# One prologue for both layers: token rows first, weight parts made by two engines, graph weights prepared ahead of the recurrence

## The chip, the cores and the metric

One core of a Trainium2 chip. The metric is device time in microseconds for one execution of the whole program; the kernel before takes 6686.61 us (median of 3 runs, 6685.62 to 6687.15).

## The reference

Input x is (8, 1024, 512) in float32. Two layers follow each other, each with a layer norm and relu ahead and a residual around it:

```
h = relu(layernorm(x))
# layer 0: a recurrence over 1024 tokens, memory m of (8, 512)
for t: u = gelu([h_t, m] @ W1.T + b1); p = u @ W2.T + b2
       g = sigmoid(p);  m = m * (1 - g) + p * g;  y_t = m
x = x + y
h = relu(layernorm(x))
# layer 1: graph attention per sequence
z_l = h @ W_lang.T;  z_g = h @ W_grav.T;  v = h @ W_V.T
A_l = relu(cosine(z_l, z_l)) off the diagonal
A_g = exp(-|z_g - z_g'|^2 / (2 sigma^2)) off the diagonal
K = w_l * rownorm(A_l * adj) + (1 - w_l) * rownorm(A_g * adj)
x = x + (K @ v) @ W_O.T
```

adj, a (1024, 1024) matrix, serves as W1 (hidden by token and memory halves) and as the mask of layer 1.

## The kernel before, in words

The program is written engine by engine, with semaphores set by hand; the order of each engine's work is the order of the code. It has three blocks, and all engines meet between them.

**Block 1, weights of layer 0** (line 127 on). Matrix products run on float16 pairs: each weight matrix is transposed, scaled by a power of two and split in a high part and a low part (what the high part leaves). SyncE loads adj, W2 and the biases. VectorE takes the maximum of each (lines 182, 185), GpSimd reduces it across partitions (line 155), VectorE makes the scales out of exponent bits (lines 192 to 198). `jobs` lists 24 jobs: 8 for W1's token half (`w1t`), 8 for its memory half (`w1m`), 8 for W2. For each, TensorE makes four 128x128 transposes into one of eight PSUM banks (line 169), VectorE writes the high part (line 211) and then the low part (line 213).

**Block 2, layer 0** (line 216 on). A chunk is 64 tokens of 8 sequences. SyncE loads the rows of a chunk (`xa`, four loads of 256 KB); VectorE normalises them (lines 445 to 463); TensorE transposes (line 576); ScalarE makes the tokens' high part with relu (line 328), VectorE their low part (line 480). For chunk 0 TensorE multiplies all tokens by `w1t` (line 662), eight output blocks `m` of 12 matmuls with 512 columns, and VectorE adds the bias (line 496). Then chunk 1 is normalised and transposed too, ScalarE copies the first bias slots (`slots_written`, line 337), and the recurrence begins: 1,024 steps in a loop whose body holds two chunks. In each step TensorE multiplies memory and hidden values (line 566), VectorE and ScalarE work in turn, and GpSimd copies the new memory into `hist` (line 312). The work on later chunks is placed between steps.

**Block 3, layer 1** (line 686 on). SyncE loads W_lang, W_grav, W_V and W_O into the tiles that later hold rows (`raw`, line 779), adj as the mask, two scalars. TensorE transposes three of the four matrices (line 1151), VectorE takes the maxima (line 914), splits W_lang and W_grav as above (lines 932, 934), copies W_O's transpose (line 941); TensorE multiplies W_V by it in float32 (line 1158), and the product is scaled and split too (line 943 on). When the matrices have been transposed, SyncE loads the first sequence's rows in one load of 2 MB (line 787, semaphore `xl_in`); VectorE masks adj's diagonal, makes the constants (lines 950 to 957), then normalises the rows (lines 962 to 976). TensorE transposes them (line 1168), ScalarE and VectorE make `hT`'s two parts (lines 824, 982). A loop over 8 sequences follows: projections (line 1138, evicted by ScalarE at 835 and 837), similarities, kernel rows, output. The next sequence's rows are loaded at line 797 and normalised inside the loop.

Of the kernel before, what the change touches and what calls it, by code (L numbers as in the profile page):

```python
# [13 lines left out]
P = 128  # L14
# [46 lines left out]
def build(nc, x, adj, b1, W2, b2, W_lang, W_grav, W_V, W_O, gate_logit, log_sigma, out):  # L61
    ctx = ExitStack()
    with ctx:
# [12 lines left out]
        ones = sb(ctx, "ones", [P, P])  # L76

# [46 lines left out]
        dve_link = sem("dve_link")  # L124


        with ExitStack() as tmp:
            adj_sb = sb(tmp, "adj_sb", [P, KH, H])
            w2_sb = sb(tmp, "w2_sb", [P, KD, H])
            wmax = sb(tmp, "wmax", [P, 2])  # L130

            jobs = ([("w1t", k, m) for k in range(KD) for m in (0, 4)]
                    + [("w1m", k, m) for k in range(KD) for m in (0, 4)]
                    + [("w2", k, 0) for k in range(KH)])
            block = tmp.enter_context(nc.Block())

            @block.sync
            def _(sp):
                sp.dma_start(adj_sb[:, :, :], adj.rearrange("(m p) k -> p m k", p=P)).then_inc(adj_in, 16)
                sp.dma_start(w2_sb[:, :, :], W2.rearrange("(m p) k -> p m k", p=P)).then_inc(w2_in, 16)  # L140
                with nc.allow_non_contiguous_dma(reason="1536 words, once"):
                    sp.dma_start(b1c[:, :], b1.rearrange("(m p) -> p m", p=P)).then_inc(bias_in, 16)
                    sp.dma_start(b2c[:, :], b2.rearrange("(m p) -> p m", p=P)).then_inc(bias_in, 16)

            @block.gpsimd
            def _(pool):
                pool.memset(ident[:, :], 0.0).then_inc(const_set, 1)
                pool.memset(ones[:, :], 1.0).then_inc(const_set, 1)
                pool.wait_ge(const_set, 2)
                pool.affine_select(ident[:, :], ident[:, :], [[-1, P]], ALU.not_equal, 1.0, base=0,  # L150
                                   channel_multiplier=1).then_inc(const_ready, 1)
                pool.affine_select(off_diag[:, :], ones[:, :], [[-1, P]], ALU.not_equal, 0.0, base=0,
                                   channel_multiplier=1).then_inc(const_ready, 1)
                pool.wait_ge(wmax_ready, 2)
                pool.partition_all_reduce(TWO_W, wmax[:, :], P, bass.bass_isa.ReduceOp.absmax).then_inc(wmax_all, 1)

            @block.tensor
            def _(pe):
                pe.wait_ge(const_ready, 2)
                pe.wait_ge(adj_in, 16)  # L160
                for n, (what, k, m) in enumerate(jobs):
                    if what == "w2" and k == 0:
                        pe.wait_ge(w2_in, 16)
                    if n >= 8:
                        pe.wait_ge(wt_done, n - 7)
                    for i in range(4):
                        src = w2_sb[:, i, k * P:(k + 1) * P] if what == "w2" else \
                            adj_sb[:, m + i, (k + KD * (what == "w1m")) * P:(k + 1 + KD * (what == "w1m")) * P]
                        last = nc.tensor.transpose(bank[n % 8][:, i * P:(i + 1) * P], src, ident[:, :])
                    last.then_inc(wt_ps_ready, 1)  # L170

            @block.vector
            def _(dve):
                n_link = [0]

                def link(ins):
                    n_link[0] += 1
# [38 lines left out]
        with ExitStack() as tmp:  # L216
# [98 lines left out]
            def _(act):  # L315
# [14 lines left out]
                for n in range(2):  # L330
                    if n:
                        act.wait_ge(fill_begun, 2 * FK)
# [972 lines left out]
```

## Time and profile before

| | |
|---|---|
| median of 3 runs | 6686.61 us |
| the profiled execution: its time, its span | 6687.23 us, 6685.5 us |
| TensorE busy (matmuls) | 6175.3 us, 92% |
| VectorE busy | 4767.4 us, 71% |
| ScalarE busy | 2625.0 us, 39% |
| GpSimd busy | 232.0 us, 3% |
| mean granted clock of TensorE | 0.67 of full speed |
| moved by DMA | 143.33 MB, 21 GB/s on average |

The page lists per engine the time in which it executed something, which says nothing on who waits for whom. For that the timeline lists instructions in order of their start; in brackets stands how long the engine had been idle, and what released it. The times above belong to one execution of the program, the profiled one; the median is that of three others.

### The profile page before, as it was taken

What the parts mean: (1) busy time and instruction counts of PE and PEld (TensorE: products, weight loads), DVE (VectorE), ACT (ScalarE), POOL (GpSimd) and SP (SyncE); (2) the same over time, 40 slices, a digit from 0 to 9 for tenths busy, and PEclk for the clock granted to TensorE, in tenths of its full rate; (3) what the DMA queues carried; (4) which work ended last, traced back from release to release, by engine and by line L of the source; (5) the groups of instructions that cost most, each with busy time, mean ns of one, the idle gap of its engine ahead of it and who ended that gap; (6) DMA issues with size and microseconds to landing.
All of it is one profiled execution on the core that took longest, in us unless ns stands there. A gap on an engine that the chain in (4) does not pass through costs nothing. (4 is left out here: it accounts for less than half of the span.)

```text
span 6685.5 us, 348101 instructions
## 1 busy us (share of the span) xinstructions
PE 6175.3 (92%) x146092; PEld 4989.1 (75%) x146092; DVE 4767.4 (71%) x26672; ACT 2625.0 (39%) x11278; POOL 232.0 (3%) x1036
## 2 busy tenths in 40 slices
PE   5999999999999999999999999999996999999999
PEld 4888888888888888888888888888884555555555
DVE  6777777777777777777777777777775666556666
ACT  1444444444444444444444444444442333333333
POOL 0000000000000000000000000000000000000000
PEclk6656565555556555655555555655566999999999
DMA  2000000000000000000000000000002101010111
GB/s 67 10 17 10 17 20 11 17 11 17 10 20 10 17 10 17 10 17 20 11 17 10 17 10 20 10 17 10 17 10 72 32 33 36 33 36 26 39 39 35
DMA packets 65454, 143.33 MB, mean 21 GB/s; under 512 B 7440, under 2 KB 7440, under 8 KB 63888
## 3 DMA queue, kind: packets, MB, share of 16 engines
q1 hardware_dynamic: 63888, 120.88, 5.8%
q8 instruction: 1175, 19.25, 1.2%
q14 instruction: 391, 3.20, 0.2%
HBM read 87.04 MB, written 33.82 MB: 18 GB/s over the span
## 5 line engine op out<-in xcount | busy, mean ns | idle before, releaser
L566 PEld LDWEIGHTS psum<-mem,w1m_hi 128*128 128x128 f16 x32768 | 1821.9, 103 | 467.6 <-DVE mem L404 438.1
L566 PE MATMUL psum<-mem,w1m_hi 128*128 128x24 bf16 x32768 | 1930.0, 181 | 204.8 <-DVE mem L404 178.4
L566 PEld LDWEIGHTS psum<-hid,w2t_hi 128*128 128x128 f16 x32768 | 1836.3, 103 | 349.6 <-DVE hid L514 341.9
L566 PE MATMUL psum<-hid,w2t_hi 128*128 128x24 bf16 x32768 | 1970.3, 181 | 104.1 <-DVE hid L514 41.3
L566 PE MATMUL psum<-hid,w2t_lo 128*128 128x24 bf16 x32768 | 1950.0, 180 | 0.2 <-issue 0.2
L566 PE MATMUL psum<-mem,w1m_lo 128*128 128x24 bf16 x32768 | 1909.2, 180 | 0.0
L566 PEld LDWEIGHTS psum<-hid,w2t_lo 128*128 128x128 f16 x32768 | 1859.8, 104 | 0.3 <-issue 0.3
L566 PEld LDWEIGHTS psum<-mem,w1m_lo 128*128 128x128 f16 x32768 | 1835.6, 103 | 0.0
L344 ACT ACTIVATE hid<-pre_sum 128x16 f32<-128x16 f32 x4096 | 805.1, 216 | 1045.3 <-DVE pre_sum L507 1023.7
L507 DVE TENSOR_REDUCE pre_sum<-psum 128x16 f32<-128x64 f32 x4096 | 816.4, 223 | 485.9 <-PE psum L566 482.8
L514 DVE TENSOR_TENSOR hid<-hid 128x16 f32<-128x16 f32 x8192 | 954.7, 171 | 0.0
L364 ACT ACTIVATE factors<-prod 128x16 f32<-128x16 f32 x2048 | 457.9, 224 | 1135.3 <-DVE prod L373 1005.3
L373 DVE TENSOR_REDUCE prod<-psum 128x16 f32<-128x64 f32 x2048 | 451.4, 220 | 497.0 <-PE psum L566 484.0
L367 ACT ACTIVATE mem<-new 128x16 f32<-128x16 f32 x2048 | 457.2, 223 | 666.7 <-DVE new L380 666.7
L380 DVE TENSOR_TENSOR_SCAN new<-factors,addends 128x48 f32<-128x48 f32 x2048 | 528.4, 258 | 129.9 <-ACT factors L364 2.1
L585 PE MATMUL psum<-tok_lo,w1t_hi 128*128 128x128 f16 x2056 | 617.8, 301 | 0.0
L585 PE MATMUL psum<-tok_hi,w1t_lo 128*128 128x128 f16 x2056 | 616.3, 300 | 0.0
L585 PE MATMUL psum<-tok_hi,w1t_hi 128*128 128x128 f16 x2056 | 535.7, 261 | 1.0 <-DVE pre L496 1.0
L398 DVE TENSOR_TENSOR mem<-new 128x16 f32<-128x16 f32 x2048 | 371.5, 181 | 71.1
L387 DVE TENSOR_TENSOR addends<-prod,new 128x32 f32<-128x32 f32 x2048 | 394.9, 193 | 35.2
L312 POOL COPY hist<-new 128x32 f32 x1024 | 227.9, 223 | 4782.8 <-DVE addends L544 4782.8
L404 DVE TENSOR_TENSOR mem<-mem 128x16 f32<-128x16 f32 x2048 | 348.7, 170 | 35.5
(212 smaller groups left out, 7111.5 us busy)
## 6 DMA issues: line engine op xcount, KB each, us to landing
xa<-in_x SPq DMA_DIRECT2D x72, 256.0 KB, 4.2
rows_l<-x SPq DMA_DIRECT2D x9, 2048.0 KB, 9.8
xc<-in_x SPq DMA_DIRECT2D x68, 256.0 KB, 3.5
x<-xo SPq DMA_DIRECT2D x65, 256.0 KB, 2.9
xr<-x SPq DMA_DIRECT2D x64, 256.0 KB, 2.7
out<-o SPq DMA_DIRECT2D x64, 256.0 KB, 2.1
adj_sb<-in_adj SPq DMA_DIRECT2D x1, 4096.0 KB, 13.2
adj_m<-in_adj SPq DMA_DIRECT2D x1, 4096.0 KB, 22.0
```

The costliest lines, as they stand in the source:

```text
L344: nc.scalar.activation(hid[:, GT * g:GT * g + GT, 0, :], pre_sum[:, GT * g:GT * g + GT, :], ACT.Gelu, scale=inv_s12).then_inc(gelu_ready[g ...
L364: nc.scalar.activation(factors[:, 2 * h:2 * h + 2, :, 1], prod[:, 2 * h:2 * h + 2, :], ACT.Tanh, scale=half_inv_s2).then_inc(operands_read ...
L367: nc.scalar.activation(mem[:, 2 * h:2 * h + 2, 0, :], new[:, 2 * h:2 * h + 2, :, NEW], ACT.Copy).then_inc(mem_ready[h], 1)
L373: nc.vector.tensor_reduce(prod[:, 2 * h:2 * h + 2, :], p_ps[h].rearrange("p m s b -> p m b s"), AX.X, ALU.add).then_inc(psum_read[h], 1)
L380: nc.vector.tensor_tensor_scan(flat(new, k), flat(factors, k), flat(addends, k), 0.0, ALU.mult, ALU.add).then_inc(mem_new[h], 1)
L387: nc.vector.tensor_tensor(addends[:, k, :, 0:2], prod[:, k, :].unsqueeze(3).to_broadcast([P, 2, B, 2]), new[:, k, :, NEW].unsqueeze(3).to_ ...
L398: nc.vector.tensor_tensor(mem[:, k, 1, :], new[:, k, :, NEW], new_hi[:, k, :], ALU.subtract).then_inc(mem_r1[h], 1)
L404: nc.vector.tensor_tensor(mem[:, k, 2, :], mem[:, k, 1, :], mem_hi[:, k, 1, :], ALU.subtract).then_inc(mem_ready[h], 1)
L507: nc.vector.tensor_reduce(pre_sum[:, GT * g:GT * g + GT, :], y_ps[g].rearrange("p m s b -> p m b s"), AX.X, ALU.add).then_inc(ysum_ready[g ...
L514: nc.vector.tensor_tensor(hid[:, k, i + 1, :], hid[:, k, i, :], hid_hi[:, k, i, :], ALU.subtract).then_inc((hid_r1, hid_ready)[i][g], 1)
L566: last = nc.tensor.matmul(banks[m // per][:, at:at + W], w[i][:, k, m * P:(m + 1) * P], parts[:, k, :, :], start=first and m % per == 0 an ...
L585: last = nc.tensor.matmul(bank[6][:, half * FW + at:half * FW + at + FW // 2], w1t[w][:, k, m * P:(m + 1) * P], x[i][:, k, half * FW + at: ...
```

## The change

- Blocks 1 and 2 become one. The row loads of chunk 0 are issued ahead of adj and W2; its rows are normalised, transposed and split first.
- The scales of W1 and W2 are made apart, each with its own reduction on GpSimd.
- In every weight job ScalarE now writes the high part (from a scaled copy) and VectorE the low part. Four banks serve the jobs (0, 1, 6, 7), so a job's transposes wait for the low part four jobs before. The first 8 jobs run ahead of the token products, two of the other 16 behind each output block `m`. ScalarE instead of VectorE adds the bias to the products. The normalisation of chunk 1 is cut into pieces between VectorE's low parts.
- W_lang, W_grav, W_V and W_O are loaded here, into `hist`, `xo`, `xc` and a tile of its own, and their 12 jobs, the product of W_V and W_O and its split stand behind the tokens of chunk 1, ahead of the recurrence. `wT` and the scales live through the whole program.
- Block 3 begins with the rows of sequence 0, and constants follow behind the rows' work. The rows of a sequence come in 8 loads of 256 KB with a semaphore each, in the loop as well.

The diff, cut to its core:

```diff
@@ SyncE, blocks 1 and 2
-                for first in range(2):
-                    sp.wait_ge(x_used, first * JT)
-                    for j in range(JT):
-                        sp.dma_start(xa[:, j, :], rows(x, first, j)).then_inc(x_in, 16)
+                for j in range(JT):
+                    sp.dma_start(xa[:, j, :], rows(x, 0, j)).then_inc(x_in, 16)
+                sp.dma_start(adj_sb[:, :, :], adj.rearrange("(m p) k -> p m k", p=P)).then_inc(adj_in, 16)
+                sp.dma_start(w2_sb, W2.rearrange("(m p) k -> p m k", p=P)).then_inc(w2_in, 16)
...
+                sp.wait_ge(x_used, JT)
+                for j in range(JT):
+                    sp.dma_start(xa[:, j, :], rows(x, 1, j)).then_inc(x_in, 16)
+                for n, w in enumerate((W_lang, W_grav, W_V, W_O)):
+                    sp.dma_start(raw[n], w.rearrange("(m p) k -> p m k", p=P)).then_inc(raw_in, 16)
+                sp.wait_ge(wt_done, VO)
+                sp.wait_ge(vo_ps, KD)
@@ ScalarE
+                def high_part(n):
+
+                    (hi, lo), scale = job_parts(n)
+                    act.wait_ge(wt_ps_ready, n + 1)
+                    nc.scalar.activation(hi, job_bank(n), ACT.Copy, scale=scale).then_inc(wt_hi_done, 1)
+
+                for k in range(KD):
+                    take_tokens(0, k, tok[0], bank[2 + k])
+                act.wait_ge(scale_set, 1)
+                for n in range(TOKEN_JOBS):
+                    high_part(n)
+                act.wait_ge(scale_set, 2)
                 act.reg_load(half_inv_s2, HALF_INV_S2[0:1, :].bitcast(I32))
...
+                for m in range(KH):
+                    act.wait_ge(pre_ps_ready, m + 1)
+                    nc.scalar.activation(pre[:, 0, m, :], bank[2 + m % 4], ACT.Identity, bias=b1c[:, m:m + 1],
+                                         scale=s2).then_inc(pre_ready, 1)
+                    high_part(TOKEN_JOBS + 2 * m)
+                    high_part(TOKEN_JOBS + 2 * m + 1)
+                for k in range(KD):
+                    take_tokens(1, k, tok[1], bank[2 + k])
+                act.wait_ge(scale_set, 3)
+                for n in range(JOBS, LATE):
+                    high_part(n)
+                act.wait_ge(scale_set, 4)
...
+                act.wait_ge(wt_done, VO + KD)
@@ VectorE
+                def low_part(n):
+
+                    (hi, lo), scale = job_parts(n)
+                    dve.wait_ge(wt_hi_done, n + 1 if n < VO else n - KD + 1)
+                    nc.vector.scalar_tensor_tensor(lo, job_bank(n), scale, hi, ALU.mult, ALU.subtract).then_inc(wt_done, 1)
...
+                pieces = norm_pieces(1)
+                for n in range(TOKEN_JOBS, JOBS):
+                    low_part(n)
+                    if n - TOKEN_JOBS < len(pieces):
+                        pieces[n - TOKEN_JOBS]()
@@ TensorE
+                def job(n):
+
+                    what, k, m = jobs[n]
+                    if n >= 4:
+                        pe.wait_ge(wt_done, n - 3)
...
+                    last.then_inc(wt_ps_ready, 1)
...
+                    if m == 4:
+                        pe.wait_ge(w2_in, 16)
+                    job(TOKEN_JOBS + 2 * m)
+                    job(TOKEN_JOBS + 2 * m + 1)
@@ block 3
-                for n, w in enumerate((W_lang, W_grav, W_V, W_O)):
-                    sp.dma_start(raw[n], w.rearrange("(m p) k -> p m k", p=P)).then_inc(w_in, 16)
+                for j in range(NT):
+                    sp.dma_start(rows_l[:, j, :], seq[0][:, j, :]).then_inc(xl_in[j], 16)
...
-                            sp.dma_start(rows_l[:, :, :], seq[bass.ds(nxt, 1), :, :, :]).then_inc(xl_in, 16)
+                            for j in range(NT):
+                                sp.dma_start(rows_l[:, j, :], seq[bass.ds(nxt, 1), :, j, :]).then_inc(xl_in[j], 16)
```

How instructions move shows best in their order on an engine. ScalarE ahead of the recurrence, before (`table` is a dummy that loads the function table, `scl` holds the scales, `tok` the tokens' parts, `pre` the token products):

```order
L321 ACT_TABLE_LOAD
L321 ACTIVATE table<-mem 128x1
L322 TENSOR_LOAD scl
L323 TENSOR_LOAD scl
L324 TENSOR_LOAD scl
L328 ACTIVATE tok_hi<-psum 128x512 [waits tok_ps_ready] x4
L328 ACTIVATE tok_hi<-psum 128x512 [waits tok_ps_ready,fill_begun]
L328 ACTIVATE tok_hi<-psum 128x512 [waits tok_ps_ready] x3
L337 ACTIVATE psum<-pre 128x4x2x8 [waits tok_ready,pre_ready]
```

With the change:

```order
L288 ACT_TABLE_LOAD
L288 ACTIVATE table<-mem 128x1 [waits preset]
L292 ACTIVATE tok_hi<-psum 128x512 [waits tok_ps_ready] x4
L298 ACTIVATE w1t_hi<-psum,scl 128x512 [waits wt_ps_ready,scale_set]
L298 ACTIVATE w1t_hi<-psum,scl 128x512 [waits wt_ps_ready] x7
L306 TENSOR_LOAD scl [waits scale_set]
L307 TENSOR_LOAD scl
L308 TENSOR_LOAD scl
L311 ACTIVATE pre<-psum,b1c 128x512 [waits pre_ps_ready]
L298 ACTIVATE w1m_hi<-psum,scl 128x512 [waits wt_ps_ready] x2
L311 ACTIVATE pre<-psum,b1c 128x512 [waits pre_ps_ready]
L298 ACTIVATE w1m_hi<-psum,scl 128x512 [waits wt_ps_ready] x2
```

Eight high parts of `w1t` and, behind the register loads, a product's eviction and two more high parts per output block now stand on ScalarE.

VectorE between the first tokens and the second part of the jobs, with the change (`wmax` is the maximum per partition, `chain` orders small operations):

```order
L469 SCALAR_TENSOR_TENSOR tok_lo<-psum,tok_hi 128x512 [waits tok_hi_ready] x4
L495 TENSOR_REDUCE wmax<-adj_sb 128x1 [waits adj_in]
L489 TENSOR_SCALAR scl<-scl 128x1 [waits wmax_all]
L490 TENSOR_SCALAR scl<-scl 128x1 [waits chain]
L491 TENSOR_SCALAR scl<-scl 128x1 [waits chain]
L492 TENSOR_SCALAR scl<-scl 128x1 [waits chain]
L484 SCALAR_TENSOR_TENSOR w1t_lo<-psum,scl,w1t_hi 128x512 [waits chain,wt_hi_done]
L484 SCALAR_TENSOR_TENSOR w1t_lo<-psum,scl,w1t_hi 128x512 [waits wt_hi_done] x7
L495 TENSOR_REDUCE wmax<-pre 128x1 [waits w2_in]
```

Before, the maximum over adj was VectorE's first instruction of the program, and each low part followed a high part of its own.

VectorE at the start of block 3, before:

```order
L914 TENSOR_REDUCE g_wmax<-rows_l 128x1 [waits w_in]
L914 TENSOR_REDUCE g_wmax<-rows_l 128x1
L919 TENSOR_TENSOR adj_m<-adj_m,off_diag 128x128 [waits adjm_in]
L919 TENSOR_TENSOR adj_m<-adj_m,off_diag 128x128 x7
L921 TENSOR_SCALAR gate<-gate 128x1 [waits gexp]
L922 RECIPROCAL gate<-gate 128x1 [waits glink]
```

With the change:

```order
L972 BN_STATS g_stats<-rows_l 128x6 [waits xl_in_0]
L972 BN_STATS g_stats<-rows_l 128x6 [waits xl_in_1]
L972 BN_STATS g_stats<-rows_l 128x6 [waits xl_in_2]
L972 BN_STATS g_stats<-rows_l 128x6 [waits xl_in_3]
L972 BN_STATS g_stats<-rows_l 128x6 [waits xl_in_4]
L972 BN_STATS g_stats<-rows_l 128x6 [waits xl_in_5]
L972 BN_STATS g_stats<-rows_l 128x6 [waits xl_in_6]
L972 BN_STATS g_stats<-rows_l 128x6 [waits xl_in_7]
L977 MEMSET g_nrm 128x8 [waits vlink]
L979 BN_AGGR g_mv<-g_stats 128x2 x8
L982 TENSOR_SCALAR g_nrm<-g_mv 128x8 [waits vlink]
L43 TENSOR_SCALAR g_nrm<-g_nrm 128x8 [waits vlink]
```

The rows' statistics come first and wait for one load each; maxima, splits and copies of weights are gone from here.

## Rows read from the trace of the kernel before

**Rows 1.** Timeline, GpSimd in the recurrence: start, duration, engine, line, [idle before].

```profile
746.86 0.22 POOL L312 COPY hist<-new 128x32 f32 x1 [7.25 <-DVE addends L544]
...
5077.68 0.22 POOL L312 COPY hist<-new 128x32 f32 x1 [4.60 <-DVE addends L544]
```

**Rows 2.** Timeline of block 1.

```profile
0.82 0.47 SPq L139 DMA_DIRECT2D adj_sb<-in_adj  x1
...
12.89 0.28 POOL L150 TENSOR_SCALAR_AFFINE_SELECT ident<-ident 128x128 f32<-128x128 f32 x1 [11.73 <-issue]
...
14.09 8.69 DVE L182 TENSOR_REDUCE wmax<-adj_sb 128x1 f32<-128x8192 f32 x1 [14.09 <-DMA adj_sb<-in_adj]
...
27.64 0.17 DVE L192 TENSOR_SCALAR scl<-scl 128x2 int32<-128x2 int32 x1 [0.54 <-POOL scl L155]
...
31.16 0.75 DVE L213 SCALAR_TENSOR_TENSOR w1t_lo<-psum,scl,w1t_hi 128x512 f16<-128x512 f32 x1
31.82 0.74 DVE L211 TENSOR_SCALAR w1t_hi<-psum,scl 128x512 f16<-128x512 f32 x1
...
33.41 1.11 PE L169 MATMUL psum<-ident,adj_sb 128*128 128x128 f32 x4 [0.33 <-DVE w1t_lo L213]
```

**Rows 3.** Timeline of block 2 ahead of the recurrence.

```profile
65.40 17.07 SPq L278 DMA_DIRECT2D xa<-in_x  x8
...
72.16 2.47 DVE L445 BATCH_NORM_STATS2 stats<-xa 128x6 f32<-128x512 f32 x4 [5.38 <-DMA xa<-in_x]
...
78.06 1.92 DVE L463 TENSOR_SCALAR xn<-xa,mv,nrm 128x512 f32<-128x512 f32 x4
...
81.18 0.60 ACT L328 ACTIVATE tok_hi<-psum 128x512 f16<-128x512 f32 x1 [14.05 <-PE psum L576]
...
84.37 0.69 DVE L480 SCALAR_TENSOR_TENSOR tok_lo<-psum,tok_hi 128x512 f16<-128x512 f32 x1 [0.16 <-ACT tok_hi L328]
...
121.13 0.23 ACT L337 ACTIVATE psum<-pre 128x64 f32<-128x64 f32 x1 [0.82 <-DVE tok_lo L480]
```

**Rows 4.** Timeline of block 3, graph weights.

```profile
5083.39 0.38 SPq L779 DMA_DIRECT2D rows_l<-in_L_gnn_W_lang  x1
...
5097.43 4.48 DVE L914 TENSOR_REDUCE g_wmax<-rows_l 128x1 f32<-128x2048 f32 x2 [17.46 <-DMA rows_g<-in_L_gnn_W_O]
...
5123.49 2.47 DVE L941 COPY v_hi<-psum 128x512 f32<-128x512 f32 x4
...
5126.02 15.66 PE L1158 MATMUL psum<-v_hi,rows_g 128*128 128x512 f32 x32 [7.05 <-DVE v_hi L941]
...
5141.72 2.29 DVE L943 TENSOR_REDUCE g_wmax<-psum 128x1 f32<-128x2048 f32 x1 [15.75 <-PE psum L1158]
```

**Rows 5.** Timeline of block 3, the first rows.

```profile
5152.47 4.85 DVE L962 BATCH_NORM_STATS2 g_stats<-rows_l 128x6 f32<-128x512 f32 x8
...
5161.12 3.74 DVE L976 TENSOR_SCALAR rows_l<-rows_l,g_mv,g_nrm 128x512 f32<-128x512 f32 x8
...
5163.18 5.72 PE L1168 MATMUL psum<-ident,rows_l 128*128 128x128 f32 x32 [21.50 <-DVE rows_l L976]
...
5191.00 0.17 DVE L1000 TENSOR_SCALAR ss<-ss 128x8 f32<-128x8 f32 x1 [20.42 <-ACT psum L837]
```

**Rows 6.** Timeline of the graph loop, ScalarE, two evictions in a row of v.

```profile
5222.93 0.60 ACT L842 ACTIVATE v_hi<-psum 128x512 f16<-128x512 f32 x1 [1.99 <-PE psum L1138]
...
5226.39 0.60 ACT L842 ACTIVATE v_hi<-psum 128x512 f16<-128x512 f32 x1 [1.89 <-PE psum L1138]
```

**Rows 7.** Windows: stretch, length, busy (instructions) per engine, granted clock, DMA.

```profile
core 0: us, PE busy (x) PEld busy (x) DVE busy (x) ACT busy (x) POOL busy (x), PEclk, DMA share, GB/s
...
85.00:88.00 3.00, 2.88 (x8) 1.01 (x8) 0.06 (x1) 0.00 (x0) 0.00 (x0) 0.52 1.05 273
88.00:107.00 19.00, 19.00 (x90) 8.62 (x88) 5.67 (x7) 0.00 (x0) 0.00 (x0) 1.00 0.08 19
```

**Rows 8.** Part 6 of the page, DMA issues: count, size, time from issue to landing.

```profile
xa<-in_x SPq DMA_DIRECT2D x72, 256.0 KB, 4.2
rows_l<-x SPq DMA_DIRECT2D x9, 2048.0 KB, 9.8
```

More of the change, by code:

```diff
@@ L216, in build @@
+        scale_set, raw_in, vo_ps = sem("scale_set"), sem("raw_in"), sem("vo_ps")
+        preset = sem("preset")
         with ExitStack() as tmp:
@@ L652, in step @@
                     turned(1)
+                def job(n):
+                    what, k, m = jobs[n]
+                    if n >= 4:
+                        pe.wait_ge(wt_done, n - 3)
+                    for i in range(4):
+                        if what in ("w1t", "w1m"):
+                            at = (k + KD * (what == "w1m")) * P
+                            src = adj_sb[:, m + i, at:at + P]
+                        elif what == "w2":
+                            src = w2_sb[:, i, k * P:(k + 1) * P]
+                        else:
+                            src = raw[{"lang": 0, "grav": 1, "wo": 3}[what]][:, i, k * P:(k + 1) * P]
+                        last = nc.tensor.transpose(job_bank(n)[:, i * P:(i + 1) * P], src, ident[:, :])
+                    last.then_inc(wt_ps_ready, 1)
+                pe.wait_ge(const_ready, 2)
                 give_tokens(0)
+                pe.wait_ge(adj_in, 16)
+                for n in range(TOKEN_JOBS):
+                    job(n)
                 pe.wait_ge(tok_ready, KD)
+                pe.wait_ge(wt_done, TOKEN_JOBS)
                 for m in range(KH):
@@ L665, in _ @@
                     last.then_inc(pre_ps_ready, 1)
-                pe.wait_ge(bias_slot, KD)
+                    if m == 4:
+                        pe.wait_ge(w2_in, 16)
+                    job(TOKEN_JOBS + 2 * m)
+                    job(TOKEN_JOBS + 2 * m + 1)
                 pe.wait_ge(pre_ready, KH)
+                give_tokens(1)
+                pe.wait_ge(raw_in, 64)
+                for n in range(JOBS, VO):
+                    job(n)
+                pe.wait_ge(wt_done, VO)
+                pe.wait_ge(tok_ready, 2 * KD)
+                for m in range(KD):
+                    for k in range(KD):
+                        last = nc.tensor.matmul(bank[2 + m][:, :], raw[2][:, k, m * P:(m + 1) * P], woT[:, k, :],
+                                                start=k == 0, stop=k == KD - 1)
+                    last.then_inc(vo_ps, 1)
                 for t in range(CH - FK, CH):
```

345 lines of the change are left out of this document (144 added, 201 removed).

## The prediction

> **What bounds the kernel now.** The page came first: its table gives TensorE as busy nearly all the time, but at a granted clock of 0.67 on average, and for most of the span 1,024 steps of a recurrence follow one another. GpSimd's copy marks each step: 4.60 us of idleness and a copy of 0.22 us, 4.82 us [rows 1]. Nothing of a step's work is edited. Then I read, in order of time, the two stretches where the recurrence is not running. Ahead of it, 121.13 us pass until the first bias slots are written [rows 3]. Behind it, from the graph layer's first load at 5083.39 to the end of its first row transposes, 5163.18 + 5.72 = 5168.90, 85.51 us pass before it can project [rows 4, 5]. In both VectorE works almost alone: a weight job takes it a high and a low part, which shows on TensorE as 0.33 us of waiting and 1.11 us of transposes, 1.44 us a job [rows 2]. So the change is worth what it takes out of those two stretches, less what it puts in; I work both out in absolute times.
>
> **The prologue, step by step.** *Rows first.* SyncE issues the four row loads at 0.82 us, where adj is issued now [rows 2]. From the issue at 65.40 to the first statistics is 6.76 us, and to the last low part of the tokens (84.37 + 0.69) 19.66 us [rows 3]; the statistics, four scalings, sixteen transposes and four splits are the same instructions in the same order. Hence 0.82 + 19.66 = 20.5 us. The transposes now also wait for the identity matrix, which GpSimd has at 12.89 + 0.28 = 13.2 us [rows 2]. The scaled rows are there at 0.82 + (79.98 - 65.40) = 15.4, so it hides, by 2 us. adj was there at 14.09 [rows 2]; issued four loads later, some 3 us, it is there at about 17, under the row work, by 3.5 us.
>
> *Scale of W1.* The maximum over adj is 8.69 us, GpSimd's reduction adds 0.54 us of waiting, four exponent operations 0.2 us each [rows 2]: scale set at 30.5 us.
>
> *Eight jobs of W1's token half.* ScalarE has never made a high part from a weight job. The nearest row is its eviction of a 128x512 bank to float16, 0.60 us [rows 3]; VectorE's low part is 0.75 us, or 0.66 to the next start where it does not wait [rows 2]. A bank's round is transposes 1.11, 0.60, 0.75 and some 0.15 for handing over, 2.6 us, over four banks 0.65 us. The bounds per job are 0.65 and today's 1.44. I take 0.72, near the lower, because the two operations are on two engines and write different tiles. First high part 0.65, eight low parts 5.8: 37.0 us.
>
> *Token products with sixteen more jobs between them.* TensorE does twelve 512-column matmuls and eight transposes per output block. The graph loop has the same mixture, with a period of 5226.39 - 5222.93 = 3.46 us [rows 6]. Eight of them are 27.7 us. The first matmuls ran at the low level, eight in 3 us, then 90 in 19 us at clock 1.00 [rows 7]: 8 x (0.375 - 0.211) = 1.3 us more. In the meantime VectorE needs 4.48 + 0.54 us for W2's maximum (as many elements as the graph layer's two, [rows 4]) and eight small operations of 0.2 us, so the second scale is there at 43.6 us. ScalarE then loads three registers, evicts the first product and makes a high part; its low part is there at about 48, when TensorE, two blocks on, wants the bank. I give 1.0 us for that. Sum: 37.0 + 27.7 + 1.3 + 1.0 = 67.0 us. What the register loads cost shows nowhere: today they lie in ScalarE's 14.05 us ahead of its first token eviction [rows 3]. 0 and 14.05 us are the bounds; with some 2 us of slack they add 0 to 12. I take 0, near which the empty stretch around them points. In this stretch VectorE has two low parts and two small pieces per block, 2.7 us of 3.46, which hides the second normalisation. If TensorE were faster than that, VectorE would be late next.
>
> *Second tokens* from the scalings' end 79.98 to 85.06, 5.1 us [rows 3]: 72.1. *Two maxima* of graph weights 4.48, GpSimd and exponents 1.35: 77.9. *Eight jobs and four copies* 0.65 + 5.8 + 2.47: 86.8. *W_V times W_O*, 16 matmuls in float32, 15.66 us: 102.5. *Maximum* 2.29, GpSimd and exponents 1.35: 106.1 [rows 4]. *Last four jobs* 0.65 + 2.9: 109.7, slots 0.1 later: **109.8 against 121.13, 11.3 us won**, although some 38 us of graph-layer work have moved in. The raw weights land long before 72 us: 4 MB took 14.0 us from issue to use (5083.39 to 5097.43) [rows 4]. GpSimd's clearing of the history moves behind its fourth reduction, still ahead of the first step's sums.
>
> **The graph layer.** Eight loads of 256 KB replace the waiting for 4 MB of weights, the jobs, the product and the constants, 5097.43 to 5152.47 [rows 4, 5]. A load of this size landed in 4.2 us at the median [rows 8], and four issued together were usable after 6.76 us [rows 3]. Eight issues at some 0.6 us put the last 4.2 us after the first; it lands at 8.5 to 11 us. I take 9.5, since the 2 MB load took 9.8 [rows 8]. One statistic remains (0.68), then 3.80 from the last statistic's end to the first scaling, 2.06 until TensorE starts, 5.72 for its transposes [rows 5]. 9.5 + 0.7 + 3.8 + 2.1 + 5.7 = 21.8 against 85.51: **63.7 us won**. The low level at the first projections would cost 1.3 us more, as above; TensorE idled 21.50 us before these transposes already [rows 5], so I take 0. ScalarE's two exponentials and their table load now stand between its last row eviction and the first projection's; if the two scalars are late (they have 6 MB ahead of them instead of 8), four banks of projections still cover it. VectorE's mask, gate and constants, a few us of small operations, go into 20.42 us of idleness [rows 5]. In the loop SyncE issues seven loads more per sequence; they stand behind the last transposes of the projections, and the rows are first read a row block later: nothing.
>
> The Trainium skill, DMA: Bandwidth & Descriptors, section Bandwidth, speaks against the eight loads: it advises batching to 1 MiB or more. By its fit of about 2.0 us plus bytes over 436 GB/s, my estimate is 2.6 us for one load alone, or 21 us for eight strictly in turn against 6.8 for one of 2 MB.
>
> **Sum.** 11.3 + 63.7 = 75.0 us off the profiled execution's 6687.23 gives 6612.2. The median of the runs is 0.6 us below that execution: **6612 us**, rounded. The forecast's own bounds are -5 (jobs at 0.65, rows at 8.5 us, hand-overs hidden) and +16 (register loads 12, rows at 11 us, low level 1.3, the rest rounding).
>
> **Rivals.** *One: the split does not overlap.* High and low part take turns as now, 1.44 us instead of 0.72, for the 20 jobs that stand alone: +14.4, 6626 us. For: four banks, not eight. Against: in the tokens' eviction both engines overlap. *Two: TensorE stays at the low level through the token products*, with a wait ahead of them and transposes between. For: it began them at 0.52 [rows 7]. Price: its matmuls of 0.21 us and transposes of (3.46 - 2.53) / 8 = 0.12 take twice as long, 3.5 us per block, for 7 blocks +24, 6636 us. Against: the same mixture in the graph loop runs in 3.46. *Three: the eight loads land one after another*, 4.2 us each, 34 us instead of 9.5: +24, 6636 us. Against: four took 6.76 and not 17. The page's batching rule, named above, would work through this. *Four, slower than before: the recurrence's instruction supply.* The loop's code moves. A return to its top already costs 7.25 us of GpSimd's idleness instead of 4.60 [rows 1]. If supply falls behind inside the loop as well, all is lost from 75.0 / 1024 = 0.073 us a step; 0.1 us a step gives 6612 + 102 = 6714 us. For: only the returns. Against: the loop's instructions are the same. *Five: nothing is won ahead of the recurrence*, through a hand-over I don't see: 6612 + 11 = 6623 us.
>
> **How the numbers follow.** Chances: forecast 0.62, one 0.09, two 0.07, three 0.06, four 0.02, five 0.14. The range 6603 to 6630 us reaches 4 us past the forecast's lower bound and takes in its upper one and cases one and five, 0.85; two, three and four are out. A measurement can tell 0.2%, 13 us; all but case four win more: faster 0.97, same 0.01, slower 0.02.
>
> **What would show it.** Last token low part at 20.5 us with adj's maximum right behind it; ScalarE and VectorE interleaved at 0.7 us a job; token products 3.5 us apart at clock 1.00; the float32 product begun near 87 us; first slots at 110. The first projection 21.8 us after the graph layer's first load. Steps of 4.82 us. It is wrong if the slots come after 118 us, if the projection comes later than 28 us, or if the mean step moves by 0.01 us, 10 us in all.

## The result, and the profile after

The changed kernel takes 6626.32 us, the median of 4 runs (6623.35 to 6631.27), beside 6686.11 us (6685.22 to 6687.15) for the kernel before in the same comparison: a ratio of 0.9912, 95% interval 0.9896 to 0.9927. That is 59.8 us won; the forecast was 74 or 75. The profiled execution took 6623.35 us with a span of 6621.6 us, 63.9 us less than before's 6685.5. The trace divides this as follows (between the starts of the rows that are named; each of the 1,024 steps of the recurrence is marked by one copy on GpSimd):

| stretch | before | after | forecast |
|---|---|---|---|
| start to the first copy of the bias slots | 121.13 | 107.47 | 109.8 |
| from there to GpSimd's first copy | 6.50 | 6.48 | same |
| first to last copy (recurrence) | 4950.05 | 4966.43 | same |
| last copy to the graph layer's first load | 5.71 | 5.71 | same |
| first load to the first projection | 85.45 | 21.31 | 21.8 |
| the rest | 1516.66 | 1514.2 | same |

Two stretches gave what was asked of them and a little more. The recurrence, of whose steps nothing was edited, took 16.4 us back.

Timeline of the kernel after, ahead of the recurrence (start, duration, queue or engine, line, operation, [idle before <- releaser]):

```profile
0.81 2.60 SPq L221 DMA_DIRECT2D xa<-in_x  x4
...
8.25 2.47 DVE L434 BATCH_NORM_STATS2 stats<-xa 128x6 f32<-128x512 f32 x4 [6.41 <-DMA xa<-in_x]
8.76 0.28 POOL L263 TENSOR_SCALAR_AFFINE_SELECT ident<-ident 128x128 f32<-128x128 f32 x1 [7.60 <-issue]
...
20.52 0.69 DVE L469 SCALAR_TENSOR_TENSOR tok_lo<-psum,tok_hi 128x512 f16<-128x512 f32 x1 [0.16 <-ACT tok_hi L292]
21.13 8.68 DVE L495 TENSOR_REDUCE wmax<-adj_sb 128x1 f32<-128x8192 f32 x1
...
31.92 5.99 DVE L484 SCALAR_TENSOR_TENSOR w1t_lo<-psum,scl,w1t_hi 128x512 f16<-128x512 f32 x8 [0.81 <-ACT w1t_hi L298]
...
37.82 4.41 DVE L495 TENSOR_REDUCE wmax<-pre 128x1 f32<-128x4096 f32 x1
38.05 0.59 PE L736 MATMUL psum<-tok_hi,w1t_hi 128*128 128x512 f16 x1 [1.65 <-DVE w1t_lo L484]
...
45.54 0.69 ACT L311 ACTIVATE pre<-psum,b1c 128x512 f32<-128x512 f32 x1 [8.41 <-issue]
...
52.67 0.69 ACT L311 ACTIVATE pre<-psum,b1c 128x512 f32<-128x512 f32 x1 [1.62 <-PE psum L736]
56.13 0.69 ACT L311 ACTIVATE pre<-psum,b1c 128x512 f32<-128x512 f32 x1 [1.62 <-PE psum L736]
...
86.36 14.00 PE L754 MATMUL psum<-adj_sb,xc 128*128 128x512 f32 x32 [1.73 <-DVE adj_sb L542]
...
100.40 2.29 DVE L495 TENSOR_REDUCE g_wmax<-psum 128x1 f32<-128x2048 f32 x1 [13.20 <-PE psum L754]
...
107.47 0.23 ACT L326 ACTIVATE psum<-pre 128x64 f32<-128x64 f32 x1 [1.06 <-DVE wT_vo_lo L484]
```

Against [rows 2, 3]: the eight low parts fill VectorE without a gap, 0.75 us each, where a job took 1.44. The product evictions at 52.67 and 56.13 are 3.46 us apart, as in the graph loop [rows 6]. ScalarE's idleness ahead of 45.54 is put down to "issue", its register loads.

Windows of the same trace (length, busy time and count of TensorE, its weight loads, VectorE, ScalarE, GpSimd; granted clock, DMA share, GB/s):

```profile
38.00:41.00 3.00, 2.95 (x8) 1.02 (x9) 3.00 (x1) 0.00 (x0) 0.00 (x0) 0.50 0.29 109
46.00:67.00 21.00, 21.00 (x125) 12.70 (x124) 16.10 (x42) 12.80 (x22) 0.00 (x0) 1.00 0.00 0
```

The products begin at the low level for some 3 us (granted 0.50, 1.2 GHz, behind 1.65 us of idleness) and then have the high one, 1.00 (2.4 GHz), through transposes and all.

Timeline of the graph layer's beginning, after:

```profile
5086.09 3.99 SPq L859 DMA_DIRECT2D rows_l<-x  x8
...
5092.99 2.68 DVE L972 BATCH_NORM_STATS2 g_stats<-rows_l 128x6 f32<-128x512 f32 x4 [0.97 <-DMA rows_l<-x]
...
5099.48 3.74 DVE L986 TENSOR_SCALAR rows_l<-rows_l,g_mv,g_nrm 128x512 f32<-128x512 f32 x8
5101.45 5.85 PEld L1183 LDWEIGHTS psum<-ident,rows_l 128*128 128x128 f32 x32 [20.07 <-DVE rows_l L986]
...
5107.40 0.39 PE L1170 MATMUL psum<-wT_grav_hi,hT_hi 128*128 128x512 f16 x1
```

The weights of [rows 4] are gone, the statistics end at 5095.67, 9.58 us after the first load.

**Where 16.4 us went.** GpSimd and TensorE in the timeline of the kernel after, at the first return to the top of the loop:

```profile
725.76 0.22 POOL L279 COPY hist<-new 128x32 f32 x1 [4.60 <-DVE addends L598]
...
728.07 0.20 PE L620 MATMUL psum<-mem,w1m_hi 128*128 128x24 bf16 x1 [3.60 <-issue]
...
731.39 0.20 PE L620 MATMUL psum<-mem,w1m_lo 128*128 128x24 bf16 x1 [2.64 <-issue]
...
736.77 0.22 POOL L279 COPY hist<-new 128x32 f32 x1 [10.79 <-DVE addends L598]
```

An ordinary step is as it was, 4.82 us. But the first step after a return now has 10.79 us of idleness where it had 7.25 [rows 1]. There are seven returns: before they took 7.45 to 8.22 us each, 54.1 in all; after, 9.93 to 11.01, 73.1 in all, so +19.1 us, while the other 1,016 steps together got 2.7 us shorter (mean 4.819 to 4.816). TensorE is "released by issue" twice: the profile shows no semaphore and no data that it waits for, it has no instruction. In the kernel before it did so once per return:

```profile
740.97 0.20 PE L566 MATMUL psum<-mem,w1m_hi 128*128 128x24 bf16 x1 [2.87 <-issue]
```

The view of TensorE's waits over the recurrence, 130 to 5060 us (what it waited for, us in total, times, longest), says the same of all seven returns; first before, then after:

```profile
PE psum L566 <- issue: 21.9, 10, 3.4
PE psum L620 <- issue: 39.7, 14, 3.7
```

So does the page's group for the low products, whose 16.2 us are the seven second stalls (after; 0.0 before):

```profile
L620 PE MATMUL psum<-mem,w1m_lo 128*128 128x24 bf16 x32768 | 1909.9, 180 | 16.2 <-issue 16.2
```

The rest of the 19.1 us is mostly the first stalls: the seven records of the branch itself are 2.1 us longer in sum (27.3 against 25.2). Counting TensorE's records (matmul, weight load, register operation) in the trace, the second stall comes 39 records after the first, at every return. And the page counts the packets in which instructions are fetched (packets, MB, share; before, then after):

```profile
q8 instruction: 1175, 19.25, 1.2%
q8 instruction: 1182, 19.37, 1.2%
```

19.37 MB in 1,182 packets are 16.4 KB each. TensorE ran 295,065 recorded instructions; 1,182 packets of 256 would be 302,592, a little more; that waits without a record and instructions fetched past a branch make up the difference is argued and not counted. Each packet has its time in the trace. At the first return the branch begins at 723.79, a packet of this queue starts at 724.86 and takes 1.50 us, and TensorE has instructions again at 727.90; the next packet starts at 728.65 and takes 1.42, and the second stall ends at 731.4. At all seven returns the second packet starts 3.1 to 4.0 us behind the first, and in the kernel before 3.1 to 3.6. So I had a theory: the loop's first instruction lies wherever the code ahead of it ends, the fetch brings a block of 256, and the 165 records that the prologue has more of on TensorE had moved it to 39 ahead of a block's end, less than the next packet needs.

### The profile page after: what moved, and what is told of

Its sections match the earlier page's. It is cut to its first block and busy times, and to the rows that moved or that the text cites. A ratio compares the mean times of both kernels' runs of the same rounds, so it can differ in the third digit from the quotient of the medians.

```text
span 6621.6 us, 348278 instructions
## 1 busy us (share of the span) xinstructions
PE 6157.5 (93%) x146092; PEld 4979.8 (75%) x146092; DVE 4735.4 (72%) x26632; ACT 2650.5 (40%) x11322; POOL 233.0 (4%) x1037
## 3 DMA queue, kind: packets, MB, share of 16 engines
q8 instruction: 1182, 19.37, 1.2%
## 5 line engine op out<-in xcount | busy, mean ns | idle before, releaser
L620 PE MATMUL psum<-mem,w1m_lo 128*128 128x24 bf16 x32768 | 1909.9, 180 | 16.2 <-issue 16.2
```

What stands on the lines that cost most here:

```text
L620: last = nc.tensor.matmul(banks[m // per][:, at:at + W], w[i][:, k, m * P:(m + 1) * P], parts[:, k, :, :], start=first and m % per == 0 an ...
```

## Experiments

Two theories stood against each other: **instruction supply**, as just told, and **the data** (weights in other tiles, graph weights held through the recurrence, other neighbours of the loads). Code can be moved without touching data: by increments of a semaphore that nobody waits for, at the start of TensorE's program, where it is idle until 16 us.

```diff
+                for n in range(44):
+                    pe.sem_inc(padding, 1)
                 pe.wait_ge(const_ready, 2)
```

**44 increments in the changed kernel.** 

> The changed kernel with 44 one-count semaphore increments more at the start of TensorE's program, where TensorE waits for the identity matrix. Theory (instruction supply): the seven returns of the recurrence's loop grew from 7.7 to 10.4 us because the loop's first instruction came to lie where only 39 of its instructions are fetched before a second fetch; 44 instructions further on the second stall (2.2 to 2.8 us each) is gone, the returns take 7.5 to 7.8 us, their sum falls by 18 to 19.5 us and the kernel takes 6604 to 6609 us. Rival (the data: the weights' new places, the loads of the following rows or the graph layer's weights held through the recurrence): nothing about the returns changes, 6622 to 6628 us.

Measured: returns of 7.38 to 7.96 us, 53.7 in all, 19.4 less; no second stall. 1,176 packets. The slots came at 108.99, 1.5 us later, which is not the increments' doing: the rows had landed 1.1 us later (first statistics after 7.5 us of idleness, not 6.4), and the other kernels with 38 to 44 increments have the slots between 106.30 and 108.59. Median 6612.13 us (6603.74 to 6620.47), ratio to before 0.989 (0.9873 to 0.9906). The data theory falls: no data moved.

The time is some 3 us above what was expected, and the trace has two things in the graph layer, whose loop over the sequences has seven returns as well. First, the 44 increments moved that loop too. In the changed kernel no second stall above 0.3 us follows its returns; now there is one at each, 17 records behind the first, of 0.9 to 1.7 us, 9.2 us in sum. One of them:

```profile
5657.09 0.39 PE L1173 MATMUL psum<-wT_grav_hi,hT_lo 128*128 128x512 f16 x1 [1.49 <-issue]
```

Second, a sequence takes longer the more of it TensorE spends at its low level. Windows from return to return (columns as above), of three sequences of the kernel in which VectorE makes the high parts too (below; it has no such stalls):

```profile
5502.71:5689.39 186.68, 177.54 (x1002) 98.61 (x1000) 118.61 (x288) 63.17 (x119) 0.00 (x0) 1.00 0.11 35
5689.39:5877.76 188.37, 179.24 (x1002) 99.07 (x1000) 118.72 (x288) 63.16 (x119) 0.00 (x0) 0.99 0.10 35
5877.76:6067.82 190.06, 180.93 (x1002) 99.52 (x1000) 118.72 (x288) 63.18 (x119) 0.00 (x0) 0.98 0.11 34
```

and two of the kernel with 44 increments:

```profile
5462.31:5649.94 187.63, 177.72 (x1002) 98.58 (x1000) 118.65 (x288) 63.03 (x119) 0.00 (x0) 1.00 0.10 35
6028.31:6219.76 191.45, 181.18 (x1003) 99.44 (x1001) 118.94 (x288) 63.02 (x119) 0.00 (x0) 0.98 0.10 34
```

With the clock at 1.00, 0.99 and 0.98 a sequence takes 186.7, 188.4 and 190.1 us, and the second stall adds 0.9 to 1.4 us at the same clock. So the increments won 19.4 us in one loop and lost up to 9.2 in the next, and the clock, at 1.00 in three of the seven sequences between two returns here and in none of the changed kernel's, hid part of the loss. With 38 and 39 increments, below, the graph loop has such stalls too, of 0.7 and 1.0 us at most.

**165 increments in the kernel before**, the same edit there. 

> The kernel before with 165 such increments at the start of TensorE's program, where it waits for the adjacency matrix; this puts its loop where the changed kernel has its own. Instruction supply: each return has a second stall, 39 records after the first, returns of 9.9 to 11.0 us, sum 16 to 21 us more, 6702 to 6707 us, prologue unchanged at 121.1 us. Rival (the data): 6685 to 6688 us, returns of 7.7 us.

Measured: 6705.90 us (6703.09 to 6708.27, 9 runs) against 6686.85, ratio 1.0028 (1.0018 to 1.0038), in a kernel that computes what it did, instruction for instruction. TensorE and GpSimd in its timeline at the first return:

```profile
739.70 0.20 PE L569 MATMUL psum<-mem,w1m_hi 128*128 128x24 bf16 x1 [2.87 <-issue]
...
742.88 0.20 PE L569 MATMUL psum<-mem,w1m_lo 128*128 128x24 bf16 x1 [2.56 <-issue]
...
748.31 0.23 POOL L315 COPY hist<-new 128x32 f32 x1 [9.97 <-DVE addends L547]
```

Returns of 10.07 to 10.68, 72.0 in all. The second stall came 35 records behind the first and not 39: the two prologues would have to differ by four instructions that leave no record; which ones is not known. The slots came at 119.88, so the increments cost nothing here, where TensorE waits for adj. This fault is the changed kernel's, made in the old one. 1,183 packets.

**140 increments in the changed kernel.** 

> The changed kernel with 140 increments. If the second fetch starts with the first and ends some 2.75 to 3.3 us after it, and 155 instructions of the loop (2.1 us of matmuls) lie ahead of it, a second stall of 0.6 to 1.3 us is left, 155 records after the first: returns of 8.2 to 9.0 us, 6610 to 6616 us. If any second block costs its whole 2.5 us, as with 39 left: 6622 to 6628 us. Under the rival (the data) also 6622 to 6628 us, but with the stall still after 39 records.

Measured: 6615.73 us (6613.43 to 6619.78), returns of 7.76 to 9.34, 57.5 in all. In five of the seven returns a short stall of 0.38 to 0.95 us stood 155 records behind the first, which is 39 - 140 + 256; in two none above 0.35 us. So the period of 256 is shown, and that the work ahead of the block's end covers the next fetch: the first 155 records take 2.7 us where nothing stalls them (kernel with 44 increments), and what was left of 3 us or somewhat more was waited for. The slots were copied at 113.88, 6.4 us later: TensorE's first transposes start at 22.40 instead of 16.21 us, released by "issue", so the increments are not free where there are many. Without that loss the time would lie below the range; four of the seven returns were cheaper than the 8.2 us expected at least.

**38 and 39 increments in the changed kernel.** If the block explanation is exact, a single instruction decides.

> The changed kernel with 38 increments at the start of TensorE's program. By 39 records between the two stalls of the changed kernel, one instruction of the loop is left ahead of the second fetch: a second stall of 2.7 to 3.4 us one record after the first, returns of 9.9 to 11.2 us (73 to 77 us in all seven), the kernel 18 to 23 us above that with 39 increments. If what counts is only roughly how far the loop has been moved, this kernel and the next are the same within 5 us.

> The changed kernel with 39 increments, one more than the run beside it. The loop's first instruction is now the first of a fetch: no second stall, returns of 7.4 to 8.0 us (52 to 56 us in all), as with 44 increments; 6604 to 6614 us.

Measured: 6628.25 us (6625.26 to 6632.13) with 38, 6609.11 us (6599.84 to 6613.44) with 39: 19 us for one increment. TensorE's and GpSimd's timeline at the first return, with 38:

```profile
729.28 0.20 PE L621 MATMUL psum<-mem,w1m_hi 128*128 128x24 bf16 x1 [5.76 <-issue]
...
735.16 0.22 POOL L280 COPY hist<-new 128x32 f32 x1 [10.14 <-DVE addends L599]
```

and with 39:

```profile
729.14 0.20 PE L621 MATMUL psum<-mem,w1m_hi 128*128 128x24 bf16 x1 [2.92 <-issue]
...
735.02 0.22 POOL L280 COPY hist<-new 128x32 f32 x1 [7.29 <-DVE addends L599]
```

With 38 the two stalls lie one record apart (the record between them is a register operation, so the row of the matmul shows them as one, 5.76 us). What the records gave in all these kernels, in microseconds (where there is no second stall, the first column is worked out from the others and the 256):

```
                 records ahead   first stall   second stall   7 returns  packets
                 of 2nd fetch
before           200 (35 + 165)  3.08 - 3.59   none           54.1       1175
before + 165     35              3.02 - 3.55   2.57 - 3.01    72.0       1183
after            39              3.27 - 3.95   2.24 - 2.82    73.1       1182
after + 38       1               3.03 - 3.50   2.85 - 3.72    75.9       1183
after + 39       256             3.11 - 3.47   none           54.0       1179
after + 44       251             3.00 - 3.57   none           53.7       1176
after + 140      155             3.09 - 4.55   0 - 0.95       57.5       1177
```

The second stall plus the time of the records ahead of it (39 take 0.6 us, 155 take 2.7, 200 take 3.3) is 2.7 to 3.8 us: the next block comes that long after the first, as the packets' starts say too, 3.1 to 4.0 us apart. The packets do not rise by one for each second stall: there are 1,179 with 39 increments and 1,183 with 38.

The Trainium skill, Runtime: NRT & Kernel Launch, section Instruction fetch mechanics, says that instructions come in 16 KiB blocks of 256, fetched one after another ahead of use, and that a taken branch to a block that is not held stops the engine until that block is fetched. The trace agrees: 16.4 KB a packet, 3.0 to 4.6 us for the branch, and the runs add that the block behind the target is waited for too, when the target lies near its block's end.

**Four chunks in a pass instead of two**, with 44 increments; the same two lines on ScalarE, VectorE and TensorE.

```diff
-                with pe.Fori(0, NCH // 2) as pair:
-                    for a in range(2):
+                with pe.Fori(0, NCH // 4) as quad:
+                    for pair, a in ((quad * 2 + n // 2, n % 2) for n in range(4)):
```

> The changed kernel with 44 increments, and four chunks in a pass of the loop on ScalarE, VectorE and TensorE in place of two: 3 returns in place of 7. If a return's price is the fetch after the branch, three dear steps of about 7.7 us are left, and four others fall to the 4.82 us of an ordinary step: 11 to 12 us less than with 44 increments alone, 6592 to 6598 us. If what makes those steps dear belongs to the chunk (its loads, its stores, the rows given back) and not to the branch, seven dear steps stay and the time is that of the 44 increments, 6604 to 6609 us.

Measured: 6600.93 us (6598.10 to 6601.40). Three dear steps, of 8.54, 8.11 and 8.32 us; the steps at which the other four returns had been are ordinary. So the price belongs to the branch and not to the chunk. Each of the three is 0.6 us dearer than those of the two-chunk loop (first stall 3.72 to 4.13 us), and the time is 3 us above the range. With the longer stall goes a packet that starts 0.0 to 0.4 us behind the branch, ahead of the target's own at 1.0 us; the target's then takes 1.7 to 1.9 us, where with 44 increments alone no packet starts within 1.4 us ahead of the branch and the target's takes 0.9 to 1.5. That the one delays the other is argued, not tested. In the profiled execution the recurrence got only 4.2 us shorter (4948.76 to 4944.60) and not 11 to 12: the dearer returns take 2 us, and the ordinary steps cost 5.2 us more in sum, at steps other than the old returns, for a reason that I don't know. The rest of the difference in time lies ahead of the recurrence (2.2 us) and in the graph layer (2.8 us), where the edit changes no instruction.

**Eight chunks in a pass**, the same edit with `NCH // 8`. 

> The changed kernel with 44 increments and eight chunks in a pass on ScalarE, VectorE and TensorE: one return in place of the three of the four-pass kernel. Each return there cost 8.1 to 8.5 us against 4.82 for a step, so two fewer save 7 us: 6592 to 6596 us. If a longer pass costs fetches of its own along the way, ordinary steps get dearer and nothing is won: 6599 to 6603 us.

Measured: 6586.39 us (6585.49 to 6587.32), ratio to before 0.9856 (0.984 to 0.9873). Its one return, on GpSimd:

```profile
2583.81 0.23 POOL L280 COPY hist<-new 128x32 f32 x1 [7.93 <-DVE addends L599]
```

One return of 8.15 us, ordinary steps of 4.820, the recurrence 4934.6 us against 4944.6 with three returns. The rest of the gain over the four-chunk loop, 4 us, is in the graph layer (1537.3 us behind the last copy against 1541.8), where nothing was edited and where all these kernels lie between 1537 and 1545. It is the clock: three of seven sequences took 190 us in the four-chunk kernel and one here, the others 188. The version won 7.5 us more than the 7 expected, and so lies 5.6 us below the range: 4.5 of them are these, the other 3 are ordinary steps. This version beats both kernels: the changed one by 6626.32 - 6586.39 = 39.9 us, or by 36 if the two comparisons are put on one footing by their runs of before (6686.11 and 6682.26).

The remaining three undo one part of the change each, and leave TensorE's instruction count as it is, so the second stall stays in them.

**VectorE makes the high parts too**; ScalarE's calls of `high_part` are taken out.

```diff
                 def low_part(n):
...
+                    dve.wait_ge(*((wt_ps_ready, n + 1) if n < VO else (vo_ps, KD)))
+                    nc.vector.tensor_scalar(hi, job_bank(n), scale, None, ALU.mult).then_inc(wt_hi_done, 1)
```

> The changed kernel, but VectorE makes the high parts of the 36 weight jobs as well, right ahead of each low part, and ScalarE none; TensorE's program stays as long as it was. Theory (the split over the two engines is worth what the prediction's first rival priced): 8 token jobs, 8 graph jobs and 4 of the product cost VectorE some 0.65 us more each, 13 us in all, and under the products a block needs 2 x 1.35 us and a piece of the norm against 3.46 us of TensorE, 0 to 4 us more: the first copy of the slots at 120 to 125 us instead of 107.5, the kernel 12 to 17 us above the changed one, 6636 to 6643 us. Rival (something else paces the jobs, TensorE's transposes or the waits between engines): slots before 112 us, 6624 to 6630 us. The loop's second stall stays under both.

Measured: 6642.72 us (6640.96 to 6649.13), slots at 127.73, later than at 107.47 by 20.3 us and more than I had given. From its timeline:

```profile
38.09 0.75 DVE L473 SCALAR_TENSOR_TENSOR w1t_lo<-psum,scl,w1t_hi 128x512 f16<-128x512 f32 x1
39.54 0.75 DVE L473 SCALAR_TENSOR_TENSOR w1t_lo<-psum,scl,w1t_hi 128x512 f16<-128x512 f32 x1
...
79.00 0.75 DVE L473 SCALAR_TENSOR_TENSOR w2t_lo<-psum,scl,w2t_hi 128x512 f16<-128x512 f32 x1
...
102.08 16.08 PE L743 MATMUL psum<-adj_sb,xc 128*128 128x512 f32 x32 [1.27 <-DVE adj_sb L531]
...
127.73 0.23 ACT L313 ACTIVATE psum<-pre 128x64 f32<-128x64 f32 x1 [48.00 <-DVE wT_vo_lo L473]
```

A job is 1.45 us as before the change. The last low part under the products ends at 79.75 instead of 69.23: VectorE becomes the bound there, 1.91 us a job, which I had put at 0 to 4 us for the stretch. So the split is worth 20 us here: 13 of them in the 20 jobs that stand alone (5.3, 5.2 and 2.5 us), 5.3 under the products, and 2.1 in the float32 product, which now began at the low level (granted 0.50 from 96 to 105 us) and took 16.08 us in place of 14.00.

**The first sequence's rows in one load.** ScalarE and TensorE unchanged.

```diff
-                for j in range(NT):
-                    sp.dma_start(rows_l[:, j, :], seq[0][:, j, :]).then_inc(xl_in[j], 16)
+                sp.dma_start(rows_l[:, :, :], seq[0]).then_inc(xl_in[0], 16)
...
+                sp.wait_ge(xl_in[0], 16)
+                for j in range(1, NT):
+                    sp.sem_inc(xl_in[j], 16)
```

> The changed kernel with the rows of the first sequence of the graph layer in one 2 MB load again. Theory: the single load lands at 9.5 to 10 us and the eight statistics (0.67 us each) start only then, so they end at 15 us instead of 9.6: first projection 26 to 27.5 us after the first load instead of 21.3, the kernel 5 to 6 us later (6629 to 6634 us). Rival (eight loads of 256 KB pay their fixed cost one behind the other, and one load lands sooner): first projection at 21 us or before, no time lost.

Measured, from its timeline:

```profile
5083.81 0.39 SPq L858 DMA_DIRECT2D rows_l<-x  x1
...
5093.84 4.85 DVE L974 BATCH_NORM_STATS2 g_stats<-rows_l 128x6 f32<-128x512 f32 x8 [13.46 <-DMA rows_l<-x]
...
5110.78 0.38 PE L1172 MATMUL psum<-wT_grav_hi,hT_hi 128*128 128x512 f16 x1
```

First projection 26.97 us after the first load, 5.7 us later than with eight loads. The median, 6625.75 us (6623.98 to 6627.14), does not show it: against the runs of before beside it the kernel is 3.3 us slower than the changed one, and 5.7 us is less than the 7.9 us by which the changed kernel's own runs differ. What eight loads are worth to the whole program is therefore not shown; to the first projection it is. One load was usable after 10.03 us, and eight after 8.9 us at most (the last of four statistics without a gap starts 0.67 us ahead of their end at 9.58), the first of them already after 2.8 us.

The batching rule that the prediction had taken from the Trainium skill, DMA: Bandwidth & Descriptors, section Bandwidth, does not serve here: with one load the first projection came 5.7 us later. Eight loads of 256 KB from one queue overlapped, and the trace has neither the 21 us of the estimate for eight in turn nor the 6.8 of the one for a single load (the fit behind both estimates was made on transfers issued by GpSimd; these are SyncE's).

**adj and W2 ahead of the rows**, two lines of SyncE moved up.

```diff
+                sp.dma_start(adj_sb[:, :, :], adj.rearrange("(m p) k -> p m k", p=P)).then_inc(adj_in, 16)
+                sp.dma_start(w2_sb, W2.rearrange("(m p) k -> p m k", p=P)).then_inc(w2_in, 16)
                 for j in range(JT):
                     sp.dma_start(xa[:, j, :], rows(x, 0, j)).then_inc(x_in, 16)
-                sp.dma_start(adj_sb[:, :, :], adj.rearrange("(m p) k -> p m k", p=P)).then_inc(adj_in, 16)
-                sp.dma_start(w2_sb, W2.rearrange("(m p) k -> p m k", p=P)).then_inc(w2_in, 16)
```

> The changed kernel with the adjacency matrix and W2 loaded ahead of the four loads of rows. If the queue delivers in order, the rows come behind 6 MB and the first statistics start at 20 us or later instead of 8.25, the largest element of the adjacency matrix is looked for behind the tokens, and the slots are copied 10 to 14 us later, at 118 to 122 us; 6635 to 6641 us. Rival (the loads share the bandwidth): rows at 10 to 12 us, slots 2 to 5 us later, 6627 to 6632 us.

Measured: 6637.06 us (6632.87 to 6639.27), slots at 122.38. Statistics and adj's maximum:

```profile
23.65 2.47 DVE L434 BATCH_NORM_STATS2 stats<-xa 128x6 f32<-128x512 f32 x4 [21.80 <-DMA xa<-in_x]
...
36.53 8.68 DVE L495 TENSOR_REDUCE wmax<-adj_sb 128x1 f32<-128x8192 f32 x1
```

The rows came 15.4 us later, behind the 6 MB, and the slots 14.9 us later. With the weights first, the merged prologue (slots at 122.38) is no shorter than the old one (121.13), though it holds the graph layer's weights as well.

## Why the prediction was right in its stretches and wrong between them

**Ahead of the recurrence: right, 2.3 us too high.** Last token low part at 21.2 (forecast 20.5; the rows were usable after 7.4 us, not 6.8), scale of W1 at 31.1 (30.5), first eight jobs done at 37.9 (37.0), products 67.2 (67.0), second tokens 71.6 (72.1), graph scales 77.3 (77.9), jobs and copies 86.3 (86.8), maximum of the product begun at 100.4 (102.5), slots 107.5 (109.8). The one term off by more than 1 us is the float32 product, taken at 15.66 us from [rows 4] and measured at 14.00: it had the high clock from its start (granted 1.00, behind 1.73 us of idleness), where before it began at 0.52 for 3.5 us behind 7.05 us of idleness. The register loads, bounded by 0 and 12, cost about 1.3 us on ScalarE (last scale 44.3, eviction 45.54) and nothing on the path: TensorE waited nowhere between 38.05 and the products' end.

**The graph layer: right.** 9.58 to the end of the statistics where 9.5 + 0.7 was forecast, then 3.81, 1.97 and 5.95 us: 21.31 against 21.8.

**The recurrence: wrong.** The step that failed is "Nothing of a step's work is edited", from which the sum took 0 for 4,950 us. The forecast's own mark, a mean step moved by 0.01 us, was passed: 4.8388 to 4.8548, +0.016. The fourth rival had the right mechanism, "the loop's code moves", and even the row that shows its price, the 7.25 us of a return. It priced it in the wrong place, as a tenth of a microsecond within every step, 102 us in all, and dismissed it since "the loop's instructions are the same". They are; where they lie is not. The price was +2.7 us at each of seven returns. For the profiled execution the sum closes: 6612.2 + 16.4 here, - 2.3 in the prologue, - 0.5 at the graph layer's start, - 2.5 in the rest, is 6623.3, and it took 6623.35. Of the 2.5, 1.8 lie in the first sequence, 184.69 us at a granted clock of 0.99 before and 182.85 at 1.00 after. That 6626 us lies within 6603 to 6630 is luck: the room above 6612 had been left for register loads, late rows and rival five, and none of them came.

**The rivals.** One (no overlap of high and low part) did not happen; its price of 14.4 us for the 20 jobs that stand alone measured 13, but the whole is 20.3, as the stretch under the products and the float32 product's clock, which it left out, cost 5.3 and 2.1. Two (low clock through the products) did not: 1.00 from 46 to 67 us. Three (eight loads in turn) did not: 8.9 us. Five did not: 13.7 us were won ahead of the recurrence.

**Left open.** Why ordinary steps cost more in the four-chunk loop, and whether the packet near the branch is what lengthens its stalls; why one graph sequence has more of the low clock than another; whether ScalarE's and VectorE's own returns cost something under TensorE's. None was tried.

## What to carry to other kernels

A loop is not untouched when the code ahead of it grows: look at what each return costs (here by the one engine that marks the steps, and by "issue" as the releaser), multiply it by the number of returns, and ask where in its fetch block the target lies. It can be repaired by a few harmless instructions ahead of the loop, counted and not guessed, since one more or less can be 19 us, and counted for every loop behind them: the 44 that cured this one gave the graph layer's a second stall. Fewer returns with longer bodies leave less of this to pay, wherever the head lies: 6586 us with one return, 6601 with three, 6612 with seven. And bring first what the first engine needs, in pieces that it can begin with.

## What was not expected of the hardware

- Instructions arrive in packets of 16.4 KB, with a period of 256 instructions in where TensorE stalls behind a branch. A return to a target whose block is not there costs TensorE 3.0 to 4.6 us, and a second block 2.2 to 3.7 us more if only 1 to 39 records of the recurrence lie ahead of it; with 155 it was 0 to 0.95 us, with 200 nothing above 0.6. The packets of the two blocks start 3.1 to 4.0 us apart in the kernels before and after.
- Between the returns, in passes of 34,717 recorded instructions and of four times as many, TensorE's records showed no gap above 1.1 us: the stream keeps up to within that as long as it goes straight.
- In the graph layer, where TensorE is the busy engine, a granted clock of 0.98 in place of 1.00 over a sequence is 3.4 us (190.1 against 186.7), and it differs from sequence to sequence and from kernel to kernel without an edit.
- Eight loads of 256 KB from one queue were usable within 8.9 us, one of 2 MB after 10.0.
